# Turning the last experts' exponents before the first attention projection

## The chip, the cores and the metric

The kernel runs on one core of a Trainium2 chip, whose matrix engine (PE), vector engine (DVE), scalar engine (ACT), GpSimd (POOL) and DMA queues (SP) work beside each other and meet at semaphores. The metric is the device time of one execution in microseconds (us).

## The reference

The input `x` is (128, 64, 750) in float32: 128 samples, 64 features, 750 time steps. Three layers follow each other.

- A pooling tokenizer: the time axis is padded to 752 and cut into 94 windows of 8 steps. In each window a softmax over 8 scores (a weight vector of 64 and a bias) weighs the steps, and the weighted sum is a token. The result `h` is (128, 94, 64).
- Attention with 8 heads on `layernorm(h)`, added to `h`. Scores are `q·k / 8`, a softmax over the 94 tokens weighs the tokens themselves, and a matrix of 64 x 64 for each head brings the heads together.
- A block of experts on a further layernorm, added to `h`: 4 heads of 16 features, 4 experts in each, causal attention of each expert over the tokens, a gate (softmax over the experts) that mixes them, a layernorm, a small two-layer network, another layernorm and a last gate over the heads.

## The kernel before

**Tiling.** The 128 samples are worked on four at a time. Such a group is called a quad here, and there are 32. A quad's tokens (94, held as 96) lie in three blocks of 32, so that 4 samples x 32 tokens fill 128 partitions.

**Staging.** The kernel is a software pipeline written by hand. Each engine has one function `quad(q)`, called for q from -1 to 11, with four turns v in it; turn g = 4q + v does the pieces of several quads at once, each at another stage: quad g is in its attention, quad g - 2 has its keys and values for the experts made, quad g - 3 is in its experts' softmax, and so on. `exists(g - k, NQUAD)` says whether quad g - k is there. Turns g = 3 to 31, which are 29, hold both quad g's attention and quad g - 3's experts. The order on each engine is the order of the lines; nothing is planned or reordered at run time by the kernel. An engine's `wait_ge(semaphore, count)` holds back everything that stands after it on that engine.

**The pieces around the change**, with the lines under which the profile shows them:

- `soft(g, i, bank)` on DVE takes the maximum of a score block (L1436) and subtracts it (L1439) into `pu3`; semaphores `s_shifted0` to `s_shifted2` tell of it.
- `turn_p3(f, bank)` on PE turns 128 columns of `pu3` at a time into a PSUM bank, four transpositions to a call (L782, shown as `psum<-ident_w,pu`). Calls f = 0 to 3 are of the block with 96 keys, 4 and 5 of that with 64, 6 of that with 32. Call 6 reads what the third `soft` wrote, and it writes bank 7.
- `exp_p3(f, bank)` on ACT takes the exponent of that bank into `pT3` (L1169, `pT<-psum 128x512` or `96x512`). `mix3` on PE reads it later in the turn.
- `project(p, i, low, high)` on PE multiplies the normalized tokens by a weight of two heads' queries and keys. It is two matmuls of 64 rows, one on the upper and one on the lower half of the array, which run at the same time and write banks `low` and `high` (L685). Each of these float32 matmuls shows as two records, called its two passes here.
- `copy_k(p, hp, bank)` on ACT copies such a bank into `kp` (L1119); `at_q` counts these copies. `score` on PE (L693) reads `kp` in the second half of the turn.
- `front_pair(k, low, high)` and `front_last(low, high)` on PE make the experts' keys and values (L731; `front_last` also holds L742). They are of 64 rows as well. `front_last(4, 1)` writes bank 1, which `project(v % 2, 0, 0, 1)` wrote before it, so it stands behind a wait for `at_q`: the copy of bank 1 must be done. `front_kp` (L1154) and `front_vc` (L1161) on ACT copy their results.
- After these come, on PE, `pool_x` (L635), `front_pair(0, 3, 7)` (L731), `project(v % 2, 1, 1, 6)` (L685), `mix` (L703), `score` (L693) and `layer2` (L824); ACT copies what `mix` made (`copy_cT`, L1131) and takes the attention's exponents (`exp_s`, L1126).

Of the kernel before, what the change touches and what calls it, by code (L numbers as in the profile page):

```python
# [29 lines left out]
def exists(m, total):  # L30

    return not isinstance(m, int) or 0 <= m < total
# [10 lines left out]
def audio_tower(nc, x, tok_w, tok_b, attn_q, attn_k, attn_vo, hl_w, hl_b, wq, wk, wv, gate_w, gate_b,  # L43
                ln_g, ln_b, fc1_w, fc1_b, fc2_w, fc2_b, fnorm_g, fnorm_b, fgate_w, out):
    with ExitStack() as ctx:
# [3 lines left out]
        def sem(name):  # L49
            return ctx.enter_context(nc.semaphore(name))  # L50
# [66 lines left out]
        NQUAD = NBATCH // 4  # L117
# [151 lines left out]
        p_turned = sem("p_turned")  # L269
# [334 lines left out]
        def _(pe):  # L604
# [77 lines left out]
            def project(p, i, low, high):  # L682
                for half in range(2):
                    rows = slice(64 * half, 64 * half + 64)
                    mm = pe.matmul(psum[:, (low, high)[half], 0:4 * TP], g_w[rows, i, :], xT[rows, p, :, :].rearrange("p b t -> p (b t)"),  # L685
                                   start=True, stop=True)
                mm.then_inc(at_pa if i == 0 else at_pb, 1)
# [84 lines left out]
            def turn_p3(f, bank):  # L772
                j = ORDER[PT_J[f]]
                for e in range(NE):
                    if j == 2:
                        src, rows = pu3[2][:, e, f, :], TP
                    elif j == 1:
                        n, a = 2 * (f - 4) + e // 2, e % 2
                        src, rows = pu3[1][:, n, 2 * a:2 * a + 2, :].rearrange("p e u -> p (e u)"), 128
                    else:  # L780
                        src, rows = pu3[0][:, e, :, :].rearrange("p n u -> p (n u)"), 128
                    mm = pe.transpose(psum[0:rows, bank, 128 * e:128 * e + 128], src, ident)  # L782
                mm.then_inc(p_turned, 1)
# [43 lines left out]
            def quad(q):  # L827
                for v in range(4):
                    g = 4 * q + v
# [61 lines left out]
                            pe.wait_ge(x_scaled, 3 * g + 5)  # L891
                    if exists(g - 2, NQUAD):
                        pe.wait_ge(f_xT, g - 1)
                    if exists(g, NQUAD):
                        project(v % 2, 0, 0, 1)
                    if exists(g - 3, NQUAD):
                        turn_p3(6, 7)
                    if g + 1 == 0:
                        pe.wait_ge(tok_ready, ((g + 1) // 2) + 1)
                        make_g(0)  # L900
# [184 lines left out]
            for q in range(-1, 12):  # L1085
                quad(q)

        @block.scalar
        def _(act):
# [28 lines left out]
            def copy_k(p, hp, bank):  # L1118
                act.activation(kp[:, p, :, hp, :], psum[:, bank, 0:4 * TP].rearrange("p (b t) -> p b t", b=4),  # L1119
                               ACT.Copy).then_inc(at_q, 1)  # L1120
# [43 lines left out]
            def exp_p3(f, bank):  # L1164

                i = PT_J[f]
                j = ORDER[i]
                rows = TP if j == 2 else 128
                act.activation(pT3[j][:, f - (0, 4, 6)[i], :, :, :].rearrange("p e b t -> p (e b t)"), psum[0:rows, bank, :], ACT.Exp).then_inc(  # L1169
                    p_copied, 1)  # L1170
# [21 lines left out]
            def quad(q):  # L1192
                for v in range(4):
                    g = 4 * q + v
# [55 lines left out]
                    if exists(g - 2, NQUAD):  # L1250
                        act.wait_ge(p_turned, 7 * g - 11)
                        exp_p3(1, 5)
                        act.wait_ge(p_turned, 7 * g - 10)
                        exp_p3(3, 4)
                    if exists(g + 1, NQUAD):
                        act.wait_ge(at_pa, g + 2)
                        copy_k((v + 1) % 2, 1, 1)
                    if exists(g - 2, NQUAD):
                        act.wait_ge(p_turned, 7 * g - 9)
                        exp_p3(6, 7)  # L1260
                    if exists(g - 1, NQUAD):
                        act.wait_ge(f_kb, g)
                        front_kp((v + 1) % 2, 2, 3)
# [51 lines left out]
            for q in range(-1, 12):  # L1315
                quad(q)
# [392 lines left out]
```

## Time and profile before

| what | value |
| --- | --- |
| median of 3 runs | 983.67 us (982.2 to 984.42) |
| time of the profiled execution | 985.78 us |
| span of the profiled execution, first to last instruction | 984.0 us |
| PE busy | 899.4 us, 91% |
| DVE busy | 815.5 us, 83% |
| ACT busy | 731.8 us, 74% |
| POOL busy | 718.7 us, 73% |
| DMA, q1 | 12.5% of 16 engines |

The span leaves out 1.78 us of the profiled execution that lie before its first and after its last instruction. An engine's share is that of the whole span, with the start, in which the pipeline fills, and the end, in which it empties. PE's records overlap, since matmuls are pipelined, so starts of records tell more than their lengths.

### The profile page before, as it was taken

To read this page: it belongs to the slowest core of one execution; us is meant where nothing else is said; L and a number is where in the kernel's file an instruction comes from. 1 tells how busy PE (TensorE), PEld (TensorE's weight loads), DVE (VectorE), ACT (ScalarE), POOL (GpSimd) and SP (SyncE) were. 2 spreads that over 40 slices of the span, in tenths; PEclk is the share of its full clock that TensorE was granted. 3 is DMA by queue.
4 is the path that set the end of the run, shared out by engine and by line. 5 is a ranking of instruction groups with operands and counts; after the bars stand their busy time and mean duration, and the time that the engine had idled before them with its cause. 6 is when DMAs were issued, how large, how long until landed. Compare 5 with 4: busy or idle time off the path is not lost.

```text
span 984.0 us, 44234 instructions
## 1 busy us (share of the span) xinstructions
PE 899.4 (91%) x18624; PEld 575.8 (59%) x18624; DVE 815.5 (83%) x1916; ACT 731.8 (74%) x2759; POOL 718.7 (73%) x1055
## 2 busy tenths in 40 slices
PE   3698999999999999999999999999999999999841
PEld 3375656666666666566666666666666665556530
DVE  3445677889898898989899888989889898889877
ACT  1566788887888888878888888888878888885520
POOL 2332335577888787888888787878888788879893
PEclk9878999999999999999999999999999999999975
DMA  7301111110110111111111011111100000000000
GB/s 199 98 8 41 42 42 42 42 42 10 46 44 20 33 44 46 46 46 45 45 46 38 15 43 45 45 46 46 45 14 13 9 12 12 15 13 16 18 8 17
DMA packets 40949, 36.77 MB, mean 37 GB/s; under 512 B 27312, under 2 KB 30512, under 8 KB 40752
## 3 DMA queue, kind: packets, MB, share of 16 engines
q1 hardware_dynamic: 40406, 33.91, 12.5%
q8 instruction: 147, 2.41, 1.0%
q14 instruction: 50, 0.41, 0.1%
q10 hardware_dynamic: 250, 0.05, 0.0%
q0 software_dynamic: 96, 0.00, 0.0%
HBM read 25.08 MB, written 3.08 MB: 29 GB/s over the span
## 4 chain that ended last, share of the span: by engine, by line
PE 73%; ACT 17%; DVE 6%; POOL 2%; issue 1%; DMA 1%; POOLq 0%; DVEq 0%
ACT pu L1126 14%; PE psum L782 11%; PE psum L703 7%; PE psum L811 6%; PE psum L731 6%; PE psum L685 5%; PE psum L693 5%; PE psum L767 5%; PE psum L610 4%; PE psum L635 3%; PE psum L711 3%; PE psum L801 2%; PE psum L824 2%; PE psum L797 2%; PE psum L820 2%; PE psum L621 2%
## 5 line engine op out<-in xcount | busy, mean ns | idle before, releaser
L1126 ACT ACTIVATE pu<-psum,mx 128x94 f32<-128x94 f32 x768 | 248.2, 370 | 7.9 <-DVE mx L1407 6.7
L1126 ACT ACTIVATION_READ_ACCUMULATOR pu<-psum,mx 128x1 f32 x768 | 182.3, 238 | 0.0
L1407 DVE TENSOR_REDUCE mx<-psum 128x8 f32<-128x752 f32 x96 | 90.2, 940 | 88.7 <-PE psum L693 84.5
L474 POOL TENSOR_TENSOR pu<-pu,pr 128x752 f32<-128x752 f32 x96 | 138.5, 1445 | 33.3 <-DVE pr L1411 32.8
L1169 ACT ACTIVATE pT<-psum 96x512 f32<-96x512 f32 (+1 forms) x224 | 131.3, 601 | 36.3 <-PE psum L782 31.7
L508 POOL TENSOR_TENSOR st<-st,neg_half 128x12 f32<-128x12 f32 x64 | 145.9, 2280 | 5.0
L782 PE MATMUL psum<-ident_w,pu 128*96 128x128 f32 (+1 forms) x896 | 136.9, 283 | 13.2 <-ACT pu L1126 7.4
L1436 DVE TENSOR_REDUCE mx<-psum 128x16 f32<-128x1536 f32 (+2 forms) x96 | 116.5, 1213 | 10.7 <-PE psum L767 10.5
L782 PEld LDWEIGHTS psum<-ident_w,pu 128*96 128x96 f32 (+1 forms) x896 | 97.1, 134 | 47.8 <-issue 17.5
L1439 DVE TENSOR_TENSOR pu<-psum,mx 128x1536 f32<-128x1536 f32 (+2 forms) x96 | 117.6, 1225 | 3.3
L693 PE MATMUL psum<-kp,xT 64*32 64x376 f32 x1536 | 83.4, 491 | 8.4 <-ACT pu L1126 6.5
L1415 DVE STREAM_TRANSPOSE pT<-pu 128x768 f32<-128x768 f32 x96 | 87.7, 942 | 0.0
L1131 ACT ACTIVATE cT<-psum 128x384 f32<-128x384 f32 x128 | 53.9, 494 | 34.5 <-PE psum L703 34.4
L731 PE MATMUL psum<-x3T,aq 64*128 64x384 f32 x256 | 79.5, 527 | 0.0
L811 PE MATMUL psum<-gx,ct 128*32 128x84 f32 x3072 | 77.7, 240 | 0.9 <-issue 0.6
L811 PEld LDWEIGHTS psum<-gx,ct 128*32 128x32 f32 x3072 | 58.2, 110 | 25.4 <-issue 25.1
L1173 ACT ACTIVATE oc<-psum 128x336 f32<-128x336 f32 x96 | 42.9, 447 | 39.9 <-PE psum L811 39.8
L703 PE MATMUL psum<-pT,xn 32*64 32x384 f32 x1536 | 70.1, 489 | 1.2 <-DVE pT L1415 0.9
L767 PE MATMUL psum<-kp,sxT 32*32 32x256 f32 (+2 forms) x3072 | 69.8, 390 | 0.0
L1119 ACT ACTIVATE kp<-psum 128x384 f32<-128x384 f32 x128 | 59.7, 499 | 13.2 <-PE psum L685 13.2
L525 POOL TENSOR_TENSOR ft<-ft,fx 128x192 f32<-128x192 f32 x29 | 17.2, 592 | 70.0 <-DVE ft L1515 70.0
L1447 DVE SCALAR_TENSOR_TENSOR ct<-sxT,psum 128x512 f32<-128x512 f32 x96 | 65.6, 683 | 3.3 <-PE psum L801 1.1
(187 smaller groups left out, 2199.5 us busy)
## 6 DMA issues: line engine op xcount, KB each, us to landing
xs<-in_x SPq DMA_DIRECT2D x64, 375.0 KB, 4.2
vb<-va SPq DMA_DIRECT2D x32, 128.0 KB, 2.2
out_h<-ho SPq DMA_DIRECT2D x126, 16.0 KB, 1.4
out_h<-ho SPq DMA_DIRECT2D x126, 7.5 KB, 1.4
vc<-va SPq DMA_DIRECT2D x96, 16.0 KB, 2.3
gx<-in_L_ffn_gate_w SPq DMA_DIRECT2D x16, 0.2 KB
fc<-in_L_ffn_fc_w SPq DMA_DIRECT2D x12, 1.0 KB
fc<-in_L_ffn_fc_b SPq DMA_DIRECT2D x12, 0.1 KB
```

The costliest lines, as they stand in the source:

```text
L474: pool.tensor_tensor(p, p, bcast(pr[:, j, :, :].rearrange("p a b -> p (a b)"), 2, NTOK), ALU.mult).then_inc(at_normed, 1)
L508: pool.tensor_tensor(st[:, k, 3, :], st[:, k, 2, :], neg_half[:, 0:NJ * NH], ALU.pow).then_inc(rstd, 1)
L693: mm = pe.matmul(psum[TB * b:TB * b + TB, (low, high)[par], 0:HP * NTOK], xT[rows, p, b, TB * j:TB * j + TB], kp[rows, p, b, :, 0:NTOK], s ...
L703: mm = pe.matmul(psum[64 * par:64 * par + 64, banks[b], 0:HP * TP], xn[rows, r, ub, 0, :], pT[rows, :, par, :, ub, :], start=(ub == 0), st ...
L731: return pe.matmul(psum[:, bank, 0:NJ * 128], w[rows], x3T[rows, :, :].rearrange("p b t -> p (b t)"), start=True, stop=True)
L767: mm = pe.matmul(psum[QB * b:QB * b + QB, bank + n, 0:NE * w].rearrange("p (e u) -> p e u", e=NE), sxT[rows, p, j, QB * b:QB * b + QB], kp ...
L782: mm = pe.transpose(psum[0:rows, bank, 128 * e:128 * e + 128], src, ident)
L811: mm = pe.matmul(psum[rows, bank, GC * e:GC * e + GC], mixed[:, rows], gx[:, e, :], start=True, stop=True)
L1126: ins = act.activation(pu[:, j, par, hp, 0:NTOK], psum[:, (low, high)[par], NTOK * hp:NTOK * hp + NTOK], ACT.Exp, bias=mx[:, j, par, hp:hp ...
L1169: act.activation(pT3[j][:, f - (0, 4, 6)[i], :, :, :].rearrange("p e b t -> p (e b t)"), psum[0:rows, bank, :], ACT.Exp).then_inc(p_copied, 1)
L1436: dve.tensor_reduce(mx3[:, i, :, :], S3(j, bank), AX.X, ALU.max).then_inc(shifted, 1)
L1439: dve.tensor_tensor(p, S3(j, bank), bcast(mx3[:, i, :, :], 3, QB * (j + 1)), ALU.subtract).then_inc(shifted, 1)
```

## The change

On PE `turn_p3(6, 7)` moves ahead of `project(v % 2, 0, 0, 1)`. Both stand, before and after, behind the same waits. On ACT, whose order answers to it, `exp_p3(6, 7)` with its wait moves ahead of `copy_k((v + 1) % 2, 1, 1)` with its own. Nothing is added or taken away, and no bank or tile changes.

```diff
@@ PE, quad @@
                     if exists(g - 2, NQUAD):
                         pe.wait_ge(f_xT, g - 1)
+                    if exists(g - 3, NQUAD):
+                        turn_p3(6, 7)
                     if exists(g, NQUAD):
                         project(v % 2, 0, 0, 1)
-                    if exists(g - 3, NQUAD):
-                        turn_p3(6, 7)
                     if g + 1 == 0:
                         pe.wait_ge(tok_ready, ((g + 1) // 2) + 1)
                         make_g(0)
@@ ACT, quad @@
                         act.wait_ge(p_turned, 7 * g - 10)
                         exp_p3(3, 4)
+                    if exists(g - 2, NQUAD):
+                        act.wait_ge(p_turned, 7 * g - 9)
+                        exp_p3(6, 7)
                     if exists(g + 1, NQUAD):
                         act.wait_ge(at_pa, g + 2)
                         copy_k((v + 1) % 2, 1, 1)
-                    if exists(g - 2, NQUAD):
-                        act.wait_ge(p_turned, 7 * g - 9)
-                        exp_p3(6, 7)
                     if exists(g - 1, NQUAD):
                         act.wait_ge(f_kb, g)
                         front_kp((v + 1) % 2, 2, 3)
```

## Rows read from the trace of the kernel before

**Rows 1.** The windows: busy time by engine (instructions), PE's clock, DMA, GB/s.

```profile
0.00:80.00 80.00, 54.64 (x655) 35.79 (x657) 34.11 (x110) 36.11 (x155) 23.97 (x57) 0.87 0.40 106
...
400.00:600.00 200.00, 197.12 (x4124) 124.41 (x4122) 177.59 (x420) 164.92 (x619) 166.10 (x239) 1.00 0.16 45
...
870.00:984.00 114.00, 71.71 (x1612) 47.71 (x1608) 92.48 (x205) 49.73 (x155) 85.21 (x113) 0.83 0.07 15
```

**Rows 2.** The chain that ended last, two turns: start, us, what.

```profile
489.79 0.61 PE psum L824 x4
490.40 1.00 PE psum L797 x32
...
508.57 0.87 PE psum L782 x8
509.44 0.84 PE psum L685 x4
510.29 0.59 PE psum L782 x4
510.88 0.90 PE psum L731 x5
...
516.77 0.79 PE psum L693 x16
517.57 0.61 PE psum L824 x4
...
518.50 0.48 ACT cT L1131
...
521.92 5.14 ACT pu L1126 x32
...
527.11 0.66 PE psum L782 x4
```

**Rows 3.** PE's timeline of that turn: start us, us, instruction, count.

```profile
508.41 1.04 PE L782 MATMUL psum<-ident_w,pu 128*96 128x128 f32 x8
509.37 0.92 PE L685 MATMUL psum<-xT,g_w 64*128 64x384 f32 x4
510.22 0.66 PE L782 MATMUL psum<-ident_w,pu 128*128 128x128 f32 x4
510.81 1.23 PE L731 MATMUL psum<-x3T,aq 64*128 64x384 f32 x5
511.56 0.56 PE L742 MATMUL psum<-wtok,x3T 64*96 64x64 f32 x5
511.88 0.48 PE L731 MATMUL psum<-x3T,aq 64*128 64x384 f32 x1
...
512.30 0.86 PE L635 MATMUL psum<-xt,pick 128*32 128x192 f32 x16
513.09 0.59 PE L731 MATMUL psum<-x3T,wsx 64*128 64x384 f32 x1
```

**Rows 4.** PE's timeline, narrow windows inside the same turn, where records come apart.

```profile
509.80 0.49 PE L685 MATMUL psum<-xT,g_w 64*128 64x384 f32 x2
...
510.39 0.49 PE L782 MATMUL psum<-ident_w,pu 128*128 128x128 f32 x3
...
511.56 0.48 PE L731 MATMUL psum<-x3T,aq 64*128 64x384 f32 x1
...
513.52 0.48 PE L731 MATMUL psum<-x3T,wsx 64*128 64x384 f32 x1
...
513.84 0.49 PE L685 MATMUL psum<-xT,g_w 64*128 64x384 f32 x2
```

**Rows 5.** ACT's timeline of the same turn; in brackets its idle time and what ended it.

```profile
509.04 1.08 ACT L1169 ACTIVATE pT<-psum 96x512 f32<-96x512 f32 x2 [0.49 <-PE psum L782]
510.34 0.49 ACT L1119 ACTIVATE kp<-psum 128x384 f32<-128x384 f32 x1 [0.22 <-PE psum L685]
510.92 0.60 ACT L1169 ACTIVATE pT<-psum 128x512 f32<-128x512 f32 x1
511.77 0.87 ACT L1154 ACTIVATE kp<-psum 128x384 f32<-128x384 f32 x2 [0.26 <-PE psum L731]
512.53 0.38 ACT L1161 ACTIVATE va<-psum 96x256 f32<-96x256 f32 x1
```

**Rows 6.** The last subtraction on DVE in that turn, and in the turn before it.

```profile
508.47 0.69 DVE L1439 TENSOR_TENSOR pu<-psum,mx 128x512 f32<-128x512 f32 x1
...
480.64 0.69 DVE L1439 TENSOR_TENSOR pu<-psum,mx 128x512 f32<-128x512 f32 x1
```

**Rows 7.** `project` on PE in the turn before.

```profile
481.60 0.92 PE L685 MATMUL psum<-xT,g_w 64*128 64x384 f32 x4
```

**Rows 8.** All engines' timeline of turn 4, where DVE was late.

```profile
125.43 0.69 DVE L1439 TENSOR_TENSOR pu<-psum,mx 128x512 f32<-128x512 f32 x1
...
126.23 0.92 PE L685 MATMUL psum<-xT,g_w 64*128 64x384 f32 x4 [0.24 <-issue]
```

## The prediction

> **What bounds the kernel now.** I read the windows first: how busy each engine is by stretches, and how PE's clock stands. Between 400 and 600 us PE is busy for 197.1 of 200 us, at the full granted clock (1.00, its 2.4 GHz level); DVE has 177.6, ACT 164.9, POOL 166.1 [rows 1]. The start and the end have lower clocks and half-idle engines, but hold almost none of the 29 turns that the change touches. So in nearly all of them PE is full, and what counts is PE's time from one piece to the next.
>
> Then the chain of waits. At the place of the change it runs through PE alone: turn_p3(1) and (3), project, turn_p3(6), front_pair. In an even turn it goes over to ACT only after layer2, and comes back to PE at 527.11, since ACT's copies and exponents there start from what PE mixed; in an odd turn it goes on with PE's next matmuls [rows 2]. A nanosecond won or lost by PE between turn_p3(3) and pool_x thus moves all that follows in the turn, and the next turn.
>
> Then PE's timeline in one turn, turn 18, by starts, since the records overlap. Eight transpositions take 1.04 us, the last record 0.27 of it, so they follow each other by 0.11 and the last starts at 509.17. project starts at 509.37, its second pass at 509.80; turn_p3(6) at 510.22; front_pair at 510.81; front_last at 511.56, its second pass at 511.88; pool_x at 512.30 [rows 3, 4]. The reader is to see that the two kinds of work don't pass into each other freely. A transposition follows a transposition after 0.11, a project follows one after 0.20. A second pass of 64-row work is followed by more of it after 0.32 (513.52 to 513.84), by transpositions after 0.42 (509.80 to 510.22) [rows 4]. And a first pass with nothing of its shape ahead of it takes 0.43 (509.37 to 509.80) where one in a stream takes 0.32 [rows 3, 4]: its weight load is not hidden.
>
> ACT and DVE last. ACT waits three times here for PE, 0.49, 0.22 and 0.26 us [rows 5]: it is not the limit. DVE's last subtraction, which turn_p3(6) reads, ends at 509.16, just ahead of project [rows 6].
>
> **The change, part by part.** Nothing is removed or added; four transpositions and two matmuls change places on PE, one exponent and one copy on ACT. No DMA moves, and SP's and POOL's queues aren't passed.
>
> *PE's waits* stand ahead of both pieces, before and after, so none is passed. But project needed none of DVE's data, only its bank, and turn_p3(6) now comes first at the same release. How long after DVE's end PE can begin is seen in turn 4, where DVE was late: it ended at 126.12, project began at 126.23 [rows 8], 0.10 unrounded. In turn 18 turn_p3(6) can thus load at 509.26. A transposition that starts afresh has its followers 0.17 and then 0.11 later (510.22, 510.39) [rows 3, 4], so it costs 0.06 more than in a stream: it would run at 509.32, against 509.28 with DVE in time.
>
> *PE's seams.* Four transpositions at 0.11 bring the last one's start to 509.65. Then the seam of 0.20: project at 509.85, its second pass at 510.28. front_pair now follows work of its own shape, 0.75 after project, as project follows front_pair at 513.09 and 513.84 [rows 3, 4]: at 510.60, with its second pass at 510.92. PE would be free for front_last at 511.24, where it was 511.56: 0.32 won. The Trainium skill, TensorEngine Tiling (Array Packing), section Tiling Modes, says that changing the tiling mode drains the engine; the seams of 0.20 and 0.42 agree [rows 3, 4], and by that rule alone two of a turn's drains would go for good.
>
> *The wait that now bites.* front_last writes bank 1 and waits for copy_k, which reads it. Before, 0.54 passed from project's second pass (509.80) to copy_k's start (510.34), the copy ended at 510.83 [rows 4, 5], and front_last came only at 511.56: 0.73 to spare. Now copy_k starts at 510.28 + 0.54 = 510.82 and ends at 511.31. ACT is free for it: exp_p3(6) goes in right behind exp_p3(3) and is done by 510.63 (509.54 + 0.49 + 0.60) [rows 5]. With the 0.10 of turn 4 front_last's weights load at 511.41, 0.17 after PE was free, and unhidden: its second pass comes 0.43 later, at 511.84. Before it was 511.88. Of 0.32 won at the seams 0.28 are given back, and 0.04 stay. The Trainium skill, Perfetto Trace Analysis, section Optimizing Tensor Performance, asks that independent matmul groups rotate through different PSUM banks, so that a bank's copy overlaps the next group's matmuls; it speaks against this order, which leaves only front_pair between a bank's writing and its next use. No run here shows yet how much.
>
> *Queued behind that wait* on PE are front_last, pool_x, front_pair(0), project(1) and mix, so all the rest of the turn. *Behind the later copy_k* on ACT are front_kp and front_vc: front_pair's second pass is to be 0.32 earlier than now, so front_kp could start at 511.45 where it was 511.77 [rows 5], and the copy is done by then. Nothing else reads this copy before score, over 5 us later (516.77) [rows 2].
>
> *Sum.* The turn depends on how late DVE is. In 9 of the 29 turns it ends about 0.21 before project, as in turn 18 [rows 3, 6]: 0.04. In 16 it ends about 0.27 before (turn 17: 481.33 against 481.60) [rows 6, 7], and in turn 3 long before: there turn_p3(6) flows on without a break, and 0.085 stay. In 3 turns DVE is the later one (0.10 before, as turn 4 [rows 8]): turn_p3(6) then starts afresh with PE empty, and 0.065 are lost. Unrounded that is 17 x 0.085 + 9 x 0.045 - 3 x 0.065 = 1.65 us won. Made against the profiled execution: 985.78 - 1.65 = 984.1, a span of 984.0 - 1.65 = 982.35; that execution is 2.1 us above the median of the runs, and from the median it is 983.67 - 1.65 = 982.0.
>
> *Bounds.* The trace of before has no front_last that waits for a copy, so two prices are bounded. The unhidden load: 0.06 as for transpositions, 0.11 as for project. front_last has project's shape, so 0.11; with 0.06 the 29 turns win 1.45 more. The release: 0.10 from turn 4; the 0.21 to 0.27 between DVE's end and project in the other turns [rows 3, 6, 7] is an upper end, though there PE was still busy with turn_p3(3); 0.16 more in each turn loses 4.6 us. For a transposition behind a release in time, up to 0.04 more is possible, some 0.9 us in all.
>
> **The rivals.**
>
> *The release is dear* (slower). PE's sequencer has run ahead of the array so far; if it stands at copy_k until the array is empty, front_last and its successors might have to be fed anew. At 0.16 more a turn, 983.67 - 1.65 + 4.6 = 986.6. It decides from 0.06 more on. For it: now 0.73 us of slack stand there, and afterwards none. Against it: turn 4, where PE was released when empty and project came after 0.10.
>
> *The drains are simply saved.* If copy_k were done in time, 0.36, 0.32 and 0.20 would be won in the 17, 9 and 3 turns: 9.6 us, 974.1. For it: the seams, and the Trainium skill's sentence on drains that stands beside them. Against it: project's pass, the copy and its two hand-overs take longer than front_pair does, by 0.17.
>
> *The load is half hidden* (0.06 in place of 0.11): 983.67 - 3.1 = 980.6.
>
> *Nothing moves*: the turn is set by another ring, such as mix, ACT's copies and exponents (the ACT part of the chain) and back. Then 983.7. Against it: that ring starts from PE's mix too [rows 2].
>
> **How the numbers follow.** Measurements of this kernel tell about 0.2%, 1.97 us, from no change. The forecast, a win of some 0.5 to 2.6 us (981.1 to 983.2), has 0.62; the part of it beyond 1.97 is about 0.18. Dear release 0.12, saved drains 0.04, half-hidden load 0.10, nothing moves 0.12. Faster: 0.18 + 0.04 + 0.10 = 0.32. Same: 0.44 + 0.12 = 0.56. Slower: 0.12. The range runs from 980.0, below the half-hidden load, to 985.2, a release dearer by 0.11 a turn: it leaves out the saved drains and most of the dear release. The predicted time is the forecast's.
>
> **What would show it.** PE's timeline of a steady turn: twelve transpositions in one row of some 1.5 us; project about 0.45 later in the turn than now, front_pair 0.75 behind it in place of 1.44; the weight load of front_last after an idle stretch ended by ACT's copy_k (L1119), in most turns; its second pass 0.04 to 0.09 earlier, counted from turn_p3(3). On ACT, exp_p3(6) without idle time ahead of it, copy_k some 0.2 us of waiting for project. From project in turn 17 to project in turn 18 it is 27.77 us now (481.60 to 509.37) [rows 3, 7]; turns would be shorter by the same 0.04 to 0.09. The prediction is wrong if no wait for copy_k shows at front_last (then the drains are saved), if more than 0.15 us lie between copy_k's end and the load (then it is slower), or if PE's pieces move as said and the turns keep their length.

## The result and the profile after

The changed kernel takes 981.11 us (median of 16 runs, 979.24 to 982.64) where the kernel before takes 983.78 (16 runs, 981.97 to 985.91): a ratio of 0.9976 with a 95% interval of 0.9967 to 0.9986, so 2.4 us faster, between 1.4 and 3.2 (the medians lie 2.7 apart). The forecast was 982.0 with a range of 980.0 to 985.2. A gain is shown, since the whole interval lies below 1. The chances draw the line between "same" (0.56) and "faster" (0.32) at 0.2%; the interval reaches to both sides of that line, so it stays open which of the two it was.

The profiled execution took 982.64 us with a span of 980.6, against 985.78 and 984.0. PE is as full as it was between 400 and 600 us [rows 1], at the same granted clock. The windows (busy time by engine, PE's clock, DMA share):

```profile
400.00:600.00 200.00, 197.24 (x4170) 125.25 (x4168) 178.73 (x423) 166.15 (x628) 166.26 (x242) 1.00 0.15 45
```

The chain that ended last runs through PE at this place as before [rows 2], with the transpositions in one piece:

```profile
507.13 1.32 PE psum L782 x12
508.45 0.85 PE psum L685 x4
509.30 0.94 PE psum L731 x5
```

PE's timeline of turn 18, the turn of [rows 3, 4], and below it two narrow windows inside it that show project's second pass and front_pair:

```profile
506.96 1.49 PE L782 MATMUL psum<-ident_w,pu 128*96 128x128 f32 x12
508.38 0.92 PE L685 MATMUL psum<-xT,g_w 64*128 64x384 f32 x4
...
509.94 0.63 PE L742 MATMUL psum<-wtok,x3T 64*96 64x64 f32 x5
510.33 0.48 PE L731 MATMUL psum<-x3T,aq 64*128 64x384 f32 x1
...
510.76 0.86 PE L635 MATMUL psum<-xt,pick 128*32 128x192 f32 x16
...
508.81 0.49 PE L685 MATMUL psum<-xT,g_w 64*128 64x384 f32 x2
...
509.13 0.81 PE L731 MATMUL psum<-x3T,aq 64*128 64x384 f32 x4
```

The eighth transposition, the last of turn_p3(3), starts at 506.96 + 7 x 0.11 = 507.72. From there front_last's second pass came 2.71 us later before (509.17 to 511.88); now it comes 2.60 later (510.33). That is 0.10 won in this turn, where 0.04 was forecast. Counted in the same way over the two traces, 0.12 is won in 18 of the 29 turns and 0.10 in 8; nothing is won or lost in turns 4 and 5, and 0.04 is lost in turn 31: 2.9 us in all. Counted from that transposition, project comes 0.45 later than before, as forecast; front_pair 0.75 behind project in place of 1.44; then PE's matmuls of front_pair start at 509.13 and 509.45, and the array would be free for front_last at 509.78. Its weights load later. PE's weight loads in the same turn (in brackets the idle time of the loading side, and what ended it):

```profile
508.38 0.30 PEld L685 LDWEIGHTS psum<-xT,g_w 64*128 64x128 f32 x4 [0.17 <-issue]
508.81 0.52 PEld L731 LDWEIGHTS psum<-x3T,aq 64*128 64x128 f32 x4
509.90 0.18 PEld L731 LDWEIGHTS psum<-x3T,aq 64*128 64x128 f32 x1 [0.58 <-issue]
```

The view puts that wait down to "issue", as if nothing had been waited for. Its cause is to be read on ACT (timeline, same turn, to be set against [rows 5]), and the experiments below confirm it:

```profile
507.60 1.57 ACT L1169 ACTIVATE pT<-psum 96x512 f32<-96x512 f32 x3 [0.49 <-PE psum L782]
509.34 0.49 ACT L1119 ACTIVATE kp<-psum 128x384 f32<-128x384 f32 x1 [0.17 <-PE psum L685]
509.99 0.87 ACT L1154 ACTIVATE kp<-psum 128x384 f32<-128x384 f32 x2 [0.15 <-PE psum L731]
510.92 0.38 ACT L1161 ACTIVATE va<-psum 96x256 f32<-96x256 f32 x1
```

copy_k ends at 509.83 and the load starts at 509.90, 0.07 later. So it is in 28 of the 29 turns; in the last it is 0.11. PE's semaphore instruction ahead of front_last grew from 1.06 to 1.49 us in the median (the source line of that wait, before and then after: shortest, median and longest in ns):

```profile
L912 PEldq EVENT_SEMAPHORE  x29: 883/1057/1924, 69.5 to 839.5; - x29
L912 PEldq EVENT_SEMAPHORE  x29: 1395/1494/2097, 70.1 to 836.3; - x29
```

Its length alone doesn't show that PE was held: before, it lasted a microsecond too, while PE still had matmuls to do. The instruction also holds a wait for DVE's scaling of the samples (L1351), but that ended at 508.39, over a microsecond ahead of the copy (timeline of DVE, turn 18 of the changed kernel):

```profile
507.75 0.64 DVE L1351 TENSOR_TENSOR xt<-psum,tok_pT 128x512 f32<-128x512 f32 x1
```

From project in turn 17 to project in turn 18 it is 27.68 us (480.70 to 508.38) where it was 27.77 [rows 3, 7].

### The profile page after: what moved, and what is told of

It reads as the page before. It is cut to its first block, busy times and chain, and to the rows that moved or that the text cites. A ratio compares the mean times of both kernels' runs of the same rounds, so it can differ in the third digit from the quotient of the medians.

```text
span 980.6 us, 44234 instructions
## 1 busy us (share of the span) xinstructions
PE 898.3 (92%) x18624; PEld 577.9 (59%) x18624; DVE 815.3 (83%) x1916; ACT 731.1 (75%) x2759; POOL 719.7 (73%) x1055
## 4 chain that ended last, share of the span: by engine, by line
PE 74%; ACT 16%; DVE 6%; POOL 2%; issue 1%; DMA 1%; POOLq 0%; DVEq 0%
ACT pu L1126 13%; PE psum L782 10%; PE psum L703 7%; PE psum L811 6%; PE psum L731 6%; PE psum L685 5%; PE psum L693 5%; PE psum L767 5%; PE psum L610 4%; PE psum L635 3%; PE psum L711 3%; PE psum L801 2%; PE psum L824 2%; PE psum L797 2%; PE psum L820 2%; PE psum L621 2%
## 5 line engine op out<-in xcount | busy, mean ns | idle before, releaser
L1169 ACT ACTIVATE pT<-psum 96x512 f32<-96x512 f32 (+1 forms) x224 | 128.4, 601 | 34.4 <-PE psum L782 32.3
L782 PE MATMUL psum<-ident_w,pu 128*96 128x128 f32 (+1 forms) x896 | 130.6, 281 | 13.8 <-ACT pu L1126 7.3
L1436 DVE TENSOR_REDUCE mx<-psum 128x16 f32<-128x1536 f32 (+2 forms) x96 | 116.4, 1213 | 10.1 <-PE psum L767 10.0
L731 PE MATMUL psum<-x3T,aq 64*128 64x384 f32 x256 | 82.9, 510 | 0.0
```

What stands on the lines that cost most here:

```text
L731: return pe.matmul(psum[:, bank, 0:NJ * 128], w[rows], x3T[rows, :, :].rearrange("p b t -> p (b t)"), start=True, stop=True)
L1436: dve.tensor_reduce(mx3[:, i, :, :], S3(j, bank), AX.X, ALU.max).then_inc(shifted, 1)
```

## The experiments

Each kernel was timed in five rounds beside the kernel before on the same chip; the ratios are to that. Three chips were used, so kernels that were timed at different times are best compared by their ratios. Runs of one kernel spread over up to 5 us, so beside the ratio most verdicts rest on the rows of a turn, of turn 17 or 18. Line numbers shift by a few between kernels.

**One part alone: PE.**

```diff
--- before, PE
+                    if exists(g - 3, NQUAD):
+                        turn_p3(6, 7)
                     if exists(g, NQUAD):
                         project(v % 2, 0, 0, 1)
-                    if exists(g - 3, NQUAD):
-                        turn_p3(6, 7)
```

> PE's two pieces change places, ACT keeps the order of before (copy_k of bank 1, then exp_p3(6)). Theory A (PE's seams: two changes between 128-row and 64-row work go away and win 0.32 to 0.36 us a turn, of which front_last's wait for copy_k gives back about 0.25): copy_k starts at the same moment as in the changed kernel, since it waits for project, and exp_p3(6) has cover, so the time is the changed kernel's, about 981.1 us (0.9976 of before). Rival B (the win comes from ACT, where the exponent now runs without a wait and front_kp and front_vc come earlier): the win is lost, about 983.8.

Measured: 980.07 us, ratio 0.9961 (0.9949 to 0.9974). The win is all there without ACT's new order, so B falls. On PE the turn is that of the changed kernel (timeline, turn 18): 1.95 us from project to front_last's second pass, as there (508.38 to 510.33).

```profile
506.92 0.92 PE L685 MATMUL psum<-xT,g_w 64*128 64x384 f32 x4
...
508.87 0.48 PE L731 MATMUL psum<-x3T,aq 64*128 64x384 f32 x1
```

Its interval overlaps that of the changed kernel; which of the two is a little faster isn't settled.

**One part alone: ACT.**

```diff
--- before, ACT
+                        act.wait_ge(p_turned, 7 * g - 9)
+                        exp_p3(6, 7)
                     if exists(g + 1, NQUAD):
                         act.wait_ge(at_pa, g + 2)
                         copy_k((v + 1) % 2, 1, 1)
-                        act.wait_ge(p_turned, 7 * g - 9)
-                        exp_p3(6, 7)
```

> Only ACT's two steps change places, PE keeps the order of before (project, then turn_p3(6)). Theory A: the seams are as before, and copy_k must wait for turn_p3(6) and its exponent; it ends 1.07 us later, at about 2.53 us after project's start, front_last loads 0.07 to 0.10 behind it and its second pass comes 0.5 later than before in each of 29 turns: 14 to 16 us slower, about 998 to 1000 us. Rival B (ACT's order is what won): as fast as the changed kernel or at least no slower than before, 981 to 984.

Measured: 998.65 us, ratio 1.015 (1.0136 to 1.0163), as A said: 14.8 us are 0.51 in each of 29 turns. PE's and ACT's timelines of turn 17, PE first:

```profile
487.03 0.92 PE L685 MATMUL psum<-xT,g_w 64*128 64x384 f32 x4
487.88 0.66 PE L782 MATMUL psum<-ident_w,pu 128*128 128x128 f32 x4
488.46 0.92 PE L731 MATMUL psum<-x3T,aq 64*128 64x384 f32 x4
489.65 0.56 PE L731 MATMUL psum<-x3T,aq 64*128 64x384 f32 x1 [0.27 <-issue]
```

```profile
488.57 0.60 ACT L1169 ACTIVATE pT<-psum 128x512 f32<-128x512 f32 x1 [0.79 <-PE psum L782]
489.06 0.48 ACT L1119 ACTIVATE kp<-psum 128x384 f32<-128x384 f32 x1
```

copy_k ends at 489.54 and front_last's first matmul begins 0.1 later; again the timeline calls the wait "issue". So a copy of bank 1 that comes late does hold PE up, and the two halves of the change are not alike: PE's half wins, and ACT's half without it costs 1.5%.

**The wait taken away, behind the new order.** front_last writes bank 6, which is free there, and `front_vc` reads it from there; only turn 31 keeps bank 1 and its wait.

```diff
--- changed kernel, PE
-                            pe.wait_ge(at_q, 4 * g + 1)
...
-                        front_last(4, 1)
+                        front_last(4, 6 if exists(g + 1, NQUAD) else 1)
...
+                        pe.wait_ge(at_q, 4 * g + 1)
                     if exists(g - 2, NQUAD):
                         front_pair(0, 3, 7)
```

> The changed kernel, with front_last's second half written to bank 6 in place of bank 1 (free there once scale_x has read it, which PE waits for anyway), so that front_last no longer waits for copy_k; project(1), which writes banks 1 and 6, waits for that copy instead. Theory A: front_last follows front_pair without a break, the 0.25 us given back stay won, 29 times 0.25 is 7 us below the changed kernel: about 974 us (0.990 of before). Rival C (PE's own pieces set the time and the wait for copy_k only fills time that another wait, such as front_vc or the layernorm's scaling, would take anyway): as the changed kernel, 980 to 981.5.

Measured: 973.59 us, ratio 0.9897 (0.9884 to 0.991). This is the fastest kernel of the study, 1.0% below the kernel before. PE's timeline of turn 17: front_last's second pass comes 1.72 us after project (476.32 to 478.04), 0.23 sooner than the 1.95 of the changed kernel, which are the same in its turn 17 (480.70 to 482.65).

```profile
476.32 0.92 PE L685 MATMUL psum<-xT,g_w 64*128 64x384 f32 x4
477.07 1.13 PE L731 MATMUL psum<-x3T,aq 64*128 64x384 f32 x5
477.72 0.56 PE L742 MATMUL psum<-wtok,x3T 64*96 64x64 f32 x5
478.04 0.48 PE L731 MATMUL psum<-x3T,aq 64*128 64x384 f32 x1
...
478.46 0.86 PE L635 MATMUL psum<-xt,pick 128*32 128x192 f32 x16
479.25 0.59 PE L731 MATMUL psum<-x3T,wsx 64*128 64x384 f32 x1
```

**The same bank, in the order of before**, the same edit on the kernel before.

> The kernel before, with the same move of front_last to bank 6 and nothing else. Theory A: the wait for copy_k had 0.73 us to spare there, so taking it away changes nothing: 983.8 us, within 0.2%. Rival D (the other bank helps by itself, whatever the order): several us faster, as much as it helps behind the new order.

Measured: 983.68 us, ratio 0.9999 (0.999 to 1.0008). Where the copy had slack, its wait cost nothing. Together with the last kernel this is the seams' own price, with no wait for the copy in either: 983.68 - 973.59 = 10.1 us, 0.35 a turn. The two kernels also differ in ACT's order, but front_pair(0) starts 0.79 us behind pool_x in both, so that order holds PE up in neither. From turn_p3(3)'s last transposition to front_last's second pass it is 2.71 us in the one and 2.36 in the other (turn 17), again 0.35.

**The other bank, with ACT's order of before** (copy_k, then exp_p3(6)).

> The kernel with front_last in bank 6 behind the new order on PE, with ACT's order of before (copy_k, then exp_p3(6)). Theory A: PE no longer waits for copy_k, exp_p3(6) has cover until mix3, so nothing changes: 973.6 us as with ACT's new order, within 0.2%. Rival G (front_kp and front_vc, which then come behind exp_p3(6), get late enough for front_pair(0) to wait for front_vc): up to 0.15 us a turn lost, 978.

Measured: 977.73 us, ratio 0.9951 (0.9935 to 0.9967): G held, A missed. ACT's order, for which no worth could be seen while front_last waited for copy_k, is worth 0.14 us in the turn shown (0.18 a turn by the ratios) when it no longer does. PE's timeline and then ACT's, turn 17: front_vc ends at 480.30, so front_pair(0) starts 0.93 us behind pool_x, where it takes 0.79 with ACT's new order (478.46 to 479.25).

```profile
479.47 0.86 PE L635 MATMUL psum<-xt,pick 128*32 128x192 f32 x16
480.40 0.56 PE L731 MATMUL psum<-x3T,wsx 64*128 64x384 f32 x1
```

```profile
478.68 0.59 ACT L1168 ACTIVATE pT<-psum 128x512 f32<-128x512 f32 x1
479.16 0.88 ACT L1153 ACTIVATE kp<-psum 128x384 f32<-128x384 f32 x2
479.90 0.40 ACT L1160 ACTIVATE va<-psum 96x256 f32<-96x256 f32 x1
```

**As many seams, another place.**

```diff
--- before, PE
                         project(v % 2, 0, 0, 1)
-                    if exists(g - 3, NQUAD):
-                        turn_p3(6, 7)
...
                         front_pair(1, 2, 3)
+                    if exists(g - 3, NQUAD):
+                        turn_p3(6, 7)
```

> The kernel before, with turn_p3(6) moved the other way: behind front_pair(1), ahead of front_last; ACT's order as before. project and front_pair now stand side by side as in the changed kernel, but PE goes from 128-row to 64-row work and back as often as before (turn_p3(3) to project, front_pair to turn_p3(6), turn_p3(6) to front_last), and copy_k is done long before front_last. Theory A (the number of changes of shape is what counts): front_last's second pass 2.70 us after turn_p3(3)'s last transposition, where before has 2.71: as before, 983.8 us within 0.2%. Rival E (project and front_pair side by side, or any order without the early release of DVE's data, is what wins): about as the changed kernel, 981.

Measured: 990.26 us, ratio 1.0083 (1.0069 to 1.0097). Neither expectation held. What A said of PE up to front_last did hold, but I hadn't looked at ACT's queue: exp_p3(6) now waits for a later turn_p3(6), and front_kp and front_vc wait behind it. PE's timeline and then ACT's, turn 17:

```profile
482.15 1.04 PE L782 MATMUL psum<-ident_w,pu 128*96 128x128 f32 x8
...
485.62 0.48 PE L731 MATMUL psum<-x3T,aq 64*128 64x384 f32 x1
...
486.03 0.86 PE L635 MATMUL psum<-xt,pick 128*32 128x192 f32 x16
487.07 0.56 PE L731 MATMUL psum<-x3T,wsx 64*128 64x384 f32 x1 [0.18 <-ACT va L1162]
```

```profile
485.30 0.60 ACT L1170 ACTIVATE pT<-psum 128x512 f32<-128x512 f32 x1 [0.73 <-PE psum L782]
485.79 0.87 ACT L1155 ACTIVATE kp<-psum 128x384 f32<-128x384 f32 x2
486.53 0.39 ACT L1162 ACTIVATE va<-psum 96x256 f32<-96x256 f32 x1
```

The last transposition of turn_p3(3) is at 482.91, so front_last's second pass comes 2.71 later, as before. The loss is front_pair(0)'s wait for front_vc: 487.07 against 486.03 + 0.79, 0.25 us of the 0.28 a turn by the ratio.

**The same without ACT's share.** exp_p3(6) stands behind the two front_kp copies, and front_pair(0) waits for the exponent too.

```diff
--- the last kernel, ACT
-                        act.wait_ge(p_turned, 7 * g - 9)
-                        exp_p3(6, 7)
                     if exists(g - 1, NQUAD):
                         act.wait_ge(f_kb, g)
                         front_kp((v + 1) % 2, 2, 3)
                         front_kp((v + 1) % 2, 1, 2)
+                    if exists(g - 2, NQUAD):
+                        act.wait_ge(p_turned, 7 * g - 9)
+                        exp_p3(6, 7)
```

> As the kernel with turn_p3(6) between front_pair and front_last, but on ACT exp_p3(6) now stands behind the two front_kp copies (copy_k, front_kp, front_kp, exp_p3(6), front_vc), so that it no longer holds them and front_vc back; PE's front_pair(0) also waits for the exponent, whose bank 7 it writes. Theory A (as many changes of shape as before, so as long as before; the 0.83% of the other kernel came from ACT alone, since front_pair(0) waited for front_vc): 983.5 us, within 0.2% of before. Rival H (this place for turn_p3(6) is dearer on PE itself): still about 0.8% slower, 991.

Measured: 982.04 us, ratio 0.9996 (0.9985 to 1.0008): A. front_pair(0) is back at 0.79 us behind pool_x (PE's timeline, turn 17):

```profile
481.51 0.86 PE L635 MATMUL psum<-xt,pick 128*32 128x192 f32 x16
482.30 0.59 PE L731 MATMUL psum<-x3T,wsx 64*128 64x384 f32 x1
```

Neither project beside front_pair nor the place of turn_p3(6) wins anything; it is the number of changes of shape.

**More seams.** turn_p3(6) cut in two, two transpositions on either side of front_pair; `turn_p3` is given which of its four transpositions to make.

```diff
--- before, PE
...
-                        turn_p3(6, 7)
+                        turn_p3(6, 7, range(0, 2))
...
                         front_pair(1, 2, 3)
+                    if exists(g - 3, NQUAD):
+                        turn_p3(6, 7, range(2, NE))
```

> The kernel before, with turn_p3(6) cut in two: two transpositions stay between project and front_pair, two stand between front_pair and front_last. The same instructions, one more pair of changes between 64-row and 128-row work in each of 29 turns. Theory A: as much lost as two changes less won where no wait took it back, 0.33 to 0.36 us a turn, 10 us: about 994 us (1.010). Rival F (the changes of shape are free and the new order won by something else): as before, 983.8.

Measured: 1000.03 us, ratio 1.0185 (1.0169 to 1.0201): more than A's 1.010, since ACT's copies come late here too: front_pair(0) waits for front_vc and starts 1.03 us behind pool_x (PE's timeline, turn 17).

```profile
489.96 0.86 PE L635 MATMUL psum<-xt,pick 128*32 128x192 f32 x16
490.99 0.56 PE L731 MATMUL psum<-x3T,wsx 64*128 64x384 f32 x1 [0.18 <-ACT va L1165]
```

With ACT's order mended as above:

> As the kernel with turn_p3(6) cut in two around front_pair, with the same order on ACT (copy_k, front_kp, front_kp, exp_p3(6), front_vc) and the same wait on PE. Theory A: what is left is one pair of changes of shape in each of 29 turns at 0.35 us, 10 us: 1.0103 of before, about 993.5. Rival H: 1.0185 as without ACT's new order.

Measured: 993.5 us, ratio 1.0106 (1.0088 to 1.0125): 10.7 us for the same instructions, 0.37 a turn, and A's 0.35 lies within the interval. From project to front_last's second pass it is 2.85 us in turn 17, where it was 2.50 before (481.60 [rows 7] to 484.10), 0.35 more:

```profile
482.84 0.92 PE L685 MATMUL psum<-xT,g_w 64*128 64x384 f32 x4
...
485.69 0.48 PE L731 MATMUL psum<-x3T,aq 64*128 64x384 f32 x1
```

One rival no run was made for: that the price lies in going from transposing to multiplying, and not in the change of shape. The trace of before speaks against it. In turn 18 a matmul of 128 rows and 128 columns (`layer1`, L820) stands right ahead of transpositions of that same shape (L610). Its last pass, of 256 columns, starts at 507.75, the weights of the transposition behind it load from 507.76 on, and that transposition starts at 507.97 (PE's timeline and then PEld's, narrow windows):

```profile
507.75 0.38 PE L820 MATMUL psum<-fxT,fc 128*128 128x256 f32 x1
507.97 0.27 PE L610 MATMUL psum<-ident_w,xs 128*128 128x128 f32 x1
```

```profile
507.76 0.47 PEld L610 LDWEIGHTS psum<-ident_w,xs 128*128 128x128 f32 x3
```

That is 0.22 us, and by 0.32 for 384 columns in a stream [rows 4] a pass of 256 should take some 0.21 (an estimate): no seam and no uncovered load, though the kind of work changes. For the other way, from transposing to a matmul of the same 128 rows and columns, this trace has no case.

## Why the prediction was right, and where it was off

- *PE sets the time at this place*: right. What is won or lost there in one turn comes out 29 times: 0.51 in ACT alone, 0.35 between the two kernels with the other bank.
- *The seams are the gain*: right, and shown by three pairs of kernels. Two changes of shape fewer win 0.35 a turn (other bank against other bank), the same number at another place wins nothing (0.9996), two more lose 0.37. The Trainium skill, TensorEngine Tiling (Array Packing), section Tiling Modes, says that changing the tiling mode drains the engine; these three numbers agree with it.
- *The wait for copy_k takes most of it back*: right, and a little too dear. 0.28 was forecast for turn 18; the other bank won back 0.23 a turn by PE's rows, and 7.5 us by the medians (981.11 to 973.59), 0.26 a turn. The Trainium skill, Perfetto Trace Analysis, section Optimizing Tensor Performance, asks that independent matmul groups rotate through different PSUM banks; the 7.5 us that bank 6 won agrees with it.
- *What stays* was too little: 0.04, 0.085 and a loss of 0.065 were forecast for the 9, 16 and 3 turns, and the rows show 0.10 to 0.12 in 26 of the 29; two of the 3 lose nothing and turn 31 loses 0.04. The term that was mis-sized is the release. Its 0.10 was taken in turn 4 from DVE's end (126.12) to project's first matmul [rows 8], but was used up to the load of front_last's weights, and the 0.43 to the second pass was then counted from the load. In turn 4 itself project's load starts at 126.20, 0.07 unrounded behind DVE (timeline of PEld, before):

```profile
126.20 0.33 PEld L685 LDWEIGHTS psum<-xT,g_w 64*128 64x128 f32 x4 [0.47 <-issue]
```

  So 0.03 was counted twice in each turn. In the changed kernel the load comes 0.07 behind copy_k's end (509.83 to 509.90). The restart of turn_p3(6) behind DVE was also too dear: in turn 18 DVE ends at 507.72 (timeline of DVE),

```profile
507.03 0.69 DVE L1439 TENSOR_TENSOR pu<-psum,mx 128x512 f32<-128x512 f32 x1
```

  and the twelve transpositions take 1.49 us, where eleven steps of 0.109 and a last record of 0.27 make 1.47: 0.02 lost, not 0.04. Both errors have one sign, and make up 0.05 of the 0.06 that this turn won beyond the sum. The forecast of 1.65 us thus has the right mechanism and two prices that are too high, and no error was cancelled by another. The 2.9 us of the rows lie within the measured 1.4 to 3.2.
- *The unhidden load* of front_last: from load to second pass it took 0.43 (509.90 to 510.33), as priced; the half-hidden load doesn't occur.
- *The dear release* doesn't occur: PE's semaphore instruction lasts at least 1.40 us, so PE's sequencer stood at that wait when the array ran empty, and the load began 0.07 after the copy's end.
- *What would show it*: twelve transpositions in 1.49 us, project, front_pair, the exponent without a wait and copy_k's 0.17 of waiting came as said. The idle stretch ahead of front_last's load is there, but the waits view names "issue" and not copy_k as what ended it.
- *ACT's half* was costed at nothing. For the changed kernel no cost shows (0.9961 without it and 0.9976 with it, with intervals that overlap), but only there: alone it costs 1.5%, and behind the other bank it saves 0.5%.

## What to carry to other kernels

Where PE is full, count how often its order goes from one shape of matmul to another and back: here a pair of such changes costs 0.35 us with the same instructions, and sorting like beside like wins it. Then look at what the closer order brings together: the first bank that is written again must be copied out by then, and another bank for it won almost three times as much again. And follow the queue of the engine that copies: an exponent ahead of copies that PE waits for cost nothing, 0.14, 0.25 or 0.51 us a turn here, by which wait ended last.

## What was not expected of the hardware

PE's weight load begins 0.07 us after the end of the ACT instruction that it waits for, with an empty array (28 of 29 turns), though PE's sequencer had stood there for 1.40 us or more. The weight load of a transposition starts with the pass ahead of it (507.76 and 507.75) and is hidden, although both use all 128 rows; where the shape changes, the load starts with project's own first pass (508.38 for both) and is not hidden.
